# Attention stage: x's update split between ScalarE and GpSimd, with the order of the stage's instructions rewritten

## What was changed

The bias and the residual are taken apart. ScalarE reads PSUM, adds the bias and writes `xs`; GpSimd then adds the residual tile to `xs` in place. TensorE's next product in those banks waits for ScalarE's part alone. The orders of all pieces on the four engines are rewritten, and an iteration now spans up to eight tiles' numbers.

```diff
@@ pe_a
-            wait(pe, x_done[0], t)
-            wait(pe, x_done[1], t)
+            wait(pe, x_out[0], t)
+            wait(pe, x_out[1], t)
@@
-        def dve_x(dve, t, k, d):
-            ...
-            wait(dve, cow_mm, t + 1)
-            dve.scalar_tensor_tensor(x_view(t, d), x_psum(d), cols[:, 4:5], xr_view(k, d), ALU.add, ALU.add).then_inc(x_done[d], 1)
+        def act_x(act, t, d):
+            wait(act, cow_mm, t + 1)
+            act.activation(x_view(t, d), x_psum(d), ACT.Identity, bias=cols[:, 4:5]).then_inc(x_out[d], 1)
+
+        def pool_x(pool, t, k, d):
+            ...
+            wait(pool, x_out[d], t + 1)
+            pool.tensor_tensor(x_view(t, d), x_view(t, d), xr_view(k, d), ALU.add).then_inc(x_done[d], 1)
@@ act_iteration, new order
+            gelu(t-5, 0), x(t-6, 1), x(t-6, 0), z(t-4), squares(t-1, 1), raw(t-1, 1), exp(t-3),
+            square2(t-4), centered(t-4), t(t), scale(t-1), gelu(t-4, 1), squares(t, 0),
+            scores_t(t-2), raw(t, 0), rrep(t-4)
@@ dve_iteration, new order
+            p2(t-4, 2), p2(t-4, 3), max(t-3), shift(t-3), tn2(t-5), p1(t-2, 0), z1(t-4),
+            gated(t-5, 0), gated(t-5, 1), var1(t-1), p1(t-2, 1), p1(t-2, 2), sum(t-3),
+            reciprocal(t-3), attn(t-3), p1(t-2, 3), p2(t-3, 0), var2(t-4), p2(t-3, 1)
@@ pe_iteration, new order
+            z1(t-4), a(t-5), g(t-4), center(t-4), t(t), out(t-5, 0), out(t-5, 1), cow(t-5),
+            scores_t(t-2, 0), var2(t-4), scores_t(t-2, 1), qkv(t, 0), scores_t(t-2, 2),
+            scores_t(t-2, 3), av(t-3, 0), av(t-3, 1), scores(t-2), av(t-3, 2), rstd2(t-4),
+            av(t-3, 3), qkv(t, 1)
@@ pool_iteration
-            rstd2(t-4), bias(t-1), rstd1(t)
+            rstd2(t-6), bias(t-3), x(t-7, 1), rstd1(t-2), x(t-7, 0)
@@ run
-            for t in range(TILES + 5 - 1):
-                iteration(eng, t, t % RING, [0 <= t - s < TILES for s in range(5)])
+            for t in range(TILES + 8 - 1):
+                iteration(eng, t, t % RING, [0 <= t - s < TILES for s in range(8)])
```

More of the change, by code:

```diff
@@ L487, in attention_block @@
         qkv_mm, squares_out, raw_out = [[sem(f"{n}{g}") for g in range(2)] for n in ("qkv_mm", "squares_out", "raw_out")]
+        x_out = [sem(f"x_out{d}") for d in range(2)]
         gelu_out = [sem(f"gelu_out{e}") for e in range(2)]
@@ L828, in xr_view @@
             return xr[k % 2][:, 4 * d:4 * d + 4, :]
-        def dve_x(dve, t, k, d):
+        def act_x(act, t, d):
+            wait(act, cow_mm, t + 1)
+            act.activation(x_view(t, d), x_psum(d), ACT.Identity, bias=cols[:, 4:5]).then_inc(x_out[d], 1)
+        def pool_x(pool, t, k, d):
             if isinstance(t, int):
-                dve.wait_ge(xr_in[k % 2], 32 * (t // 2 + 1))
+                pool.wait_ge(xr_in[k % 2], 32 * (t // 2 + 1))
             else:
-                dve.wait_ge(xr_in[k % 2], (t - k % 2) * 16 + 32)
-            wait(dve, cow_mm, t + 1)
-            dve.scalar_tensor_tensor(x_view(t, d), x_psum(d), cols[:, 4:5], xr_view(k, d), ALU.add, ALU.add).then_inc(x_done[d], 1)
+                pool.wait_ge(xr_in[k % 2], (t - k % 2) * 16 + 32)
+            wait(pool, x_out[d], t + 1)
+            pool.tensor_tensor(x_view(t, d), x_view(t, d), xr_view(k, d), ALU.add).then_inc(x_done[d], 1)
         def pool_rstd1(pool, t):
@@ L861, in pe_iteration @@
         def pe_iteration(pe, t, k, tiles):
+            if tiles[4]:
+                pe_z1(pe, t - 4)
+            if tiles[5]:
+                pe_a(pe, t - 5)
+            if tiles[4]:
+                pe_g(pe, t - 4, (k - 4) % RING)
+                pe_center(pe, t - 4, (k - 4) % RING)
             if tiles[0]:
                 pe_t(pe, t, k)
+            if tiles[5]:
+                pe_out(pe, t - 5, 0)
+                pe_out(pe, t - 5, 1)
+                pe_cow(pe, t - 5, (k - 5) % RING)
             if tiles[2]:
+                pe_scores_t(pe, t - 2, 0)
+            if tiles[4]:
+                pe_var2(pe, t - 4)
+            if tiles[2]:
+                pe_scores_t(pe, t - 2, 1)
+            if tiles[0]:
+                pe_qkv(pe, t, k, 0)
+            if tiles[2]:
+                pe_scores_t(pe, t - 2, 2)
                 pe_scores_t(pe, t - 2, 3)
@@ L877, in pe_iteration, with act_iteration @@
             if tiles[0]:
-                pe_qkv(pe, t, k, 0)
-            if tiles[3]:
-                pe_z1(pe, t - 3)
-            if tiles[4]:
[L882 to L891, removed]
-            if tiles[1]:
[L893 to L905, removed]
+                pe_qkv(pe, t, k, 1)
+        def act_iteration(act, t, k, tiles):
+            if tiles[5]:
+                act_gelu(act, t - 5, 0)
+            if tiles[6]:
+                act_x(act, t - 6, 1)
+                act_x(act, t - 6, 0)
+            if tiles[4]:
+                act_z(act, t - 4)
+            if tiles[1]:
+                act_squares(act, t - 1, 1)
+                act_raw(act, t - 1, (k - 1) % RING, 1)
             if tiles[3]:
@@ L908, in act_iteration @@
             if tiles[4]:
+                act_square2(act, t - 4)
                 act_centered(act, t - 4)
-                act_square2(act, t - 4)
+            if tiles[0]:
+                act_t(act, t, k)
             if tiles[1]:
-                act_squares(act, t - 1, 1)
+                act_scale(act, t - 1, (k - 1) % RING)
             if tiles[4]:
                 act_gelu(act, t - 4, 1)
-            if tiles[1]:
-                act_raw(act, t - 1, (k - 1) % RING, 1)
-                act_scale(act, t - 1, (k - 1) % RING)
+            if tiles[0]:
+                act_squares(act, t, 0)
@@ L918, in act_iteration, with dve_iteration @@
             if tiles[2]:
                 act_scores_t(act, t - 2)
+            if tiles[0]:
+                act_raw(act, t, k, 0)
             if tiles[4]:
                 act_rrep(act, t - 4)
-            if tiles[0]:
-                act_t(act, t, k)
+        def dve_iteration(dve, t, k, tiles):
             if tiles[4]:
-                act_gelu(act, t - 4, 0)
+                dve_p2(dve, t - 4, (k - 4) % RING, 2)
+                dve_p2(dve, t - 4, (k - 4) % RING, 3)
             if tiles[3]:
-                act_z(act, t - 3)
@@ L929, in dve_iteration @@
-        def dve_iteration(dve, t, k, tiles):
-            if tiles[1]:
-                dve_p1(dve, t - 1, (k - 1) % RING, 1)
-            if tiles[4]:
[L933 to L936, removed]
-            if tiles[2]:
[L938 to L974, removed]
+                dve_max(dve, t - 3)
+                dve_shift(dve, t - 3)
+            if tiles[5]:
+                dve_tn2(dve, t - 5)
+            if tiles[2]:
+                dve_p1(dve, t - 2, (k - 2) % RING, 0)
+            if tiles[4]:
+                dve_z1(dve, t - 4, (k - 4) % RING)
@@ new lines, in dve_iteration @@
+            if tiles[5]:
+                dve_gated(dve, t - 5, 0)
+                dve_gated(dve, t - 5, 1)
+            if tiles[1]:
+                dve_var1(dve, t - 1)
+            if tiles[2]:
+                dve_p1(dve, t - 2, (k - 2) % RING, 1)
+                dve_p1(dve, t - 2, (k - 2) % RING, 2)
+            if tiles[3]:
+                dve_sum(dve, t - 3)
+                dve_reciprocal(dve, t - 3)
+                dve_attn(dve, t - 3)
+            if tiles[2]:
+                dve_p1(dve, t - 2, (k - 2) % RING, 3)
@@ new lines, in dve_iteration, with pool_iteration @@
+            if tiles[3]:
+                dve_p2(dve, t - 3, (k - 3) % RING, 0)
+            if tiles[4]:
+                dve_var2(dve, t - 4)
+            if tiles[3]:
+                dve_p2(dve, t - 3, (k - 3) % RING, 1)
+        def pool_iteration(pool, t, k, tiles):
+            if tiles[6]:
+                pool_rstd2(pool, t - 6)
+            if tiles[3]:
+                pool_bias(pool, t - 3, (k - 3) % RING)
+            if tiles[7]:
+                pool_x(pool, t - 7, (k - 7) % RING, 1)
+            if tiles[2]:
+                pool_rstd1(pool, t - 2)
+            if tiles[7]:
+                pool_x(pool, t - 7, (k - 7) % RING, 0)
@@ L978, in sp_iteration @@
                 sp_xa(sp, t + 1, k + 1)
-            if tiles[4]:
-                sp_xr(sp, t - 4, k - 4)
+            if tiles[5]:
+                sp_xr(sp, t - 5, k - 5)
         def run(eng, iteration):
-            for t in range(TILES + 5 - 1):
-                iteration(eng, t, t % RING, [0 <= t - s < TILES for s in range(5)])
+            for t in range(TILES + 8 - 1):
+                iteration(eng, t, t % RING, [0 <= t - s < TILES for s in range(8)])
         block = ctx.enter_context(nc.Block())
```

## What the kernel has to compute

```python
    z = z @ wout.T + bout
    t = z + t
    tn2 = _ln(t, ln2g, ln2b)
    a = tn2 @ w1.T + b1
    g = t @ w2.T + b2
    m = a * gelu(g) @ w3.T + b3
    t = m + t
    y = t.transpose(0, 2, 1).reshape(b, c, h, w)
    out = einsum('bchw,oc->bohw', y, cow) + cob + res_long
...
    for _ in range(3):
        t = relu(conv(x, w1) + b1)
        x = x + (conv(t, w2) + b2) / 3
```

## Baseline

| what | value |
|---|---|
| median of 3 runs | 1152.56 us (1150.67 to 1153.24) |
| profiled execution, its own time | 1151.02 us |
| its span | 1149.2 us |
| VectorE, TensorE, ScalarE, GpSimd busy | 91%, 94%, 57%, 44% |
| granted TensorE clock, mean | 0.989 |
| last instruction of x's update begins | 605.3 us |

### Profiler output for the unedited kernel

How to read it: one execution, slowest core, us unless ns; L and a number is a source line. 1 busy time by engine, 2 the same in 40 slices (tenths; PEclk the granted TensorE clock), 3 DMA queues, 4 the chain that set the end, 5 groups by cost and what they waited for, 6 DMA issues and landing times. The chain is left out here.

```text
span 1149.2 us, 20990 instructions
## 1 busy us (share of the span) xinstructions
PE 1076.2 (94%) x7238; PEld 603.5 (53%) x7238; DVE 1044.5 (91%) x1481; ACT 652.1 (57%) x1525; POOL 506.8 (44%) x416
## 2 busy tenths in 40 slices
PE   3269999999999999999978999999999999999996
PEld 3156777777877777778743333333333333333331
DVE  5459999999999999999967999999999999999996
ACT  4567889888888888888632233252233332342332
POOL 5134555445544554455314345344344444444340
PEclk9999999999999999999997999999999999999998
DMA  8110111111111111110000000030000200030003
GB/s 305 48 36 20 38 36 32 29 38 38 29 30 38 38 29 36 32 38 12 19 19 1 1 1 1 1 74 2 1 1 16 58 1 1 1 74 1 1 1 74
DMA packets 87544, 35.83 MB, mean 31 GB/s; under 512 B 70209, under 2 KB 86850, under 8 KB 86930
## 3 DMA queue, kind: packets, MB, share of 16 engines
q1 hardware_dynamic: 85634, 33.81, 11.0%
q10 hardware_dynamic: 1040, 0.35, 0.2%
q0 software_dynamic: 768, 0.33, 0.1%
HBM read 26.09 MB, written 8.39 MB: 30 GB/s over the span
## 5 line engine op out<-in xcount | busy, mean ns | idle before, releaser
L1082 PE MATMUL acc<-mixed,cwp 128*128 128x512 f32 x768 | 355.4, 608 | 4.4 <-DVE mixed L1143 2.9
L1100 ACT ACTIVATE y<-acc,cols 128x1024 f32<-128x1024 f32 x96 | 110.3, 1209 | 271.9 <-PE acc L1092 271.9
L1082 PEld LDWEIGHTS acc<-mixed,cwp 128*128 128x128 f32 x768 | 139.9, 191 | 218.6 <-issue 202.2
L1092 PE MATMUL acc<-mixed,cwp 64*64 64x512 f32 x1536 | 184.2, 600 | 0.0
L842 POOL TENSOR_TENSOR rstd<-var,half 128x8 f32<-128x8 f32 x32 | 80.7, 2522 | 216.8 <-DVE var L733 216.8
L522 DVE TENSOR_TENSOR prod<-qkv 128x1024 f32<-128x1024 f32 x128 | 155.6, 1219 | 7.6 <-POOL qkv L738 7.3
L532 DVE TENSOR_TENSOR prod<-attn,qkv 128x1024 f32<-128x1024 f32 x128 | 155.1, 1236 | 1.1
L1142 POOL TENSOR_TENSOR mixed<-xs 128x256 f32<-128x256 f32 x92 | 74.1, 806 | 159.9 <-DVE xs L1131 159.9
L1108 DVE TENSOR_TENSOR y<-y,acc 128x512 f32<-128x512 f32 x192 | 119.9, 681 | 18.0 <-ACT y L1100 17.8
L564 PE MATMUL cb<-consts,prod 128*128 128x128 f32 x1024 | 133.3, 279 | 0.0
L1116 DVE TENSOR_TENSOR y<-y,acc 128x512 f32<-128x512 f32 x192 | 124.4, 685 | 8.8 <-PE acc L1092 6.4
(11 more groups left out here) (172 smaller groups left out, 1537.8 us busy)
## 6 DMA issues: line engine op xcount, KB each, us to landing
xs<-in_x SPq DMA_DIRECT2D x4, 2048.0 KB, 16.4
xa<-in_x SPq DMA_DIRECT2D x32, 256.0 KB, 2.7
xr<-in_x SPq DMA_DIRECT2D x64, 128.0 KB, 2.9
out_y<-xs SPq DMA_DIRECT2D x32, 256.0 KB, 4.6
cw<-in_L_conv_w POOLq DMA_DIRECT2D x2, 144.0 KB, 3.9
consts<-in_consts ACTq DMA_DIRECT2D x1, 192.0 KB
group<-in_consts SPq DMA_DIRECT2D x1, 64.0 KB
w1n<-in_L_conv_w ACTq DMA_DIRECT2D x1, 64.0 KB
```

The costliest lines, as they stand in the source:

```text
L1082: pe.matmul(psum[PSUM_PAIR[v, q, j]][i][:, :, :], weights(v, i, j).rearrange("p n o -> p (n o)"), mixed[v][i][:, s0:s0 + WIDE, j, :], star ...
L1092: m = pe.matmul(psum[PSUM_PAIR[v, q, j]][i][out, :, :], edge_weights(v, i, j)[rows, :], mixed[v][i][rows, s0 + near:s0 + near + WIDE, j, : ...
L1100: act.activation(pairs(y[i][q][:, :, :]), m1, ACT.Identity, bias=cols[:, (6, 8)[v]:(7, 9)[v]]).then_inc(m1_out[i][q], 1)
```

## On the chip

Run time went up by 0.61%.

The changed kernel takes 1159.23 us (median of 5 runs, 1157.37 to 1159.94) against 1152.56 us: the ratio is 1.0061, with a 95% interval of 1.0049 to 1.0073. It is slower by 6.7 us. The forecast was 1133 us.

The account below looks back on a forecast made before the run. The prediction took VectorE to bound the attention stage, before and after, with ScalarE within 0.2 us of it. 32 tiles at 0.8 us save 26 us: 1152.5 - 26 + 6 = 1132.5, rounded to 1133 us, range 1120 to 1150.

Parts of the forecast that it names:

- VectorE bounds the kernel: it is busy 97.1 of 100 us: Steady attention stage: VectorE sets the 16.28 us tile period, idle about 0.5 us in it.
- TensorE waits 0.76 us a tile for z1 alone, so it has room too: Attention stage: TensorE idles 0.76 us a tile for z1, so it has room and does not bound.
- A tile sheds about 0.8 us on VectorE: Two x updates leave VectorE, each freeing a 0.40 us slot; its work falls from 15.8 to 15.0 us a tile.
- ScalarE at 14.8 us, GpSimd at 10.1 us of work a tile: Attention tile: two ScalarE copies at 0.35 us raise 14.1 to 14.8; two GpSimd adds at 0.86 raise 8.4 to 10.1.
- the forecast's way to a slower kernel: Attention stage: ScalarE's in-order waits for TensorE make the period 16.9 us, ending near 1175 us; chance of slower 0.10.
- I give back about 6 us: Pipeline ends: longer filling and draining, plus the last tile's two dependent steps, cost about 6 us.

## Looking back

### Why the prediction was wrong

**The main cause.** In the attention stage TensorE was the bound, before and after. Its list of matmuls fills the whole period, 16.28 us a tile before and 16.46 us after, and what VectorE sheds becomes waiting or goes into longer instructions. These runs show it. With the split of x's update made in the old order, so that TensorE's list stayed as it was, the kernel took 1152.12 us against 1152.4, measured beside it: no gain at all. With 16 of a tile's 32 matmuls that add up the scores left out, the kernel before fell to 1141.04 us and the changed one to 1144.64 us. And with two groups of matmuls swapped in the changed kernel and nothing else, it rose to 1164.22 us.

**Why it got slower rather than staying equal.** The new order strings TensorE's groups of matmuls differently, and the same matmuls take 0.18 us a tile longer. Read from the two traces, the loss lies at one group, g (the product t @ w2.T, weights of 64x128). Before, g stands behind the second half of qkv, of the same weight shape, and its weight load starts 0.21 us ahead of its matmuls, under those of qkv: the two groups take 0.97 + 0.95 = 1.92 us, where they take 1.07 + 1.06 = 2.13 us with groups of other shapes behind them. After, g stands behind a (tn2 @ w1.T), of the same shape too, but the only group between z1 and itself. VectorE's update behind z1 (bias and residual added, not ScalarE's z copy), which g reads, ends 0.88 us after a has begun; g's load starts 0.12 us later, only 0.03 us ahead of g's matmuls, and a and g take 1.03 + 1.06 = 2.09 us, of 2.12 apart. So the old pair saves 0.21 us and the new one 0.03, and that difference is the 0.18. Each of the two orders has one more such pair, cow and t before, center and t after, and both of these save 0.16 us.

In all four traces with g behind a (the changed kernel, and it with matmuls, with GpSimd's add or with both cut down) the load starts 0.85 to 0.87 us after the start of that update, even where TensorE stood idle for it (with half of the score matmuls left out, by 0.18 and 0.27 us); that the update holds the load is therefore well supported, but no run moved the update alone, so the share of the 0.18 us that it explains is read and not tested.

In the trace the 0.18 us a tile is 5.4 us from the first tile's z copy to the last one's; 1.1 us more come at the filling and 1.8 us at the draining of the pipeline, a part of them perhaps from a lower granted clock there. That the length depends on the order is shown by the swap of g and the group behind it, center (1164.22 us, 16.46 to 16.64 us a tile), which undoes both pairs of the new order.
The Trainium skill, "TensorEngine Tiling (Array Packing)", section "Key Properties", says that changing the tiling mode, and not just the tile, drains TensorE. The trace agrees in direction: a center group takes 0.48 us when its own weight shape follows and 0.59 us when another does. But a takes 1.03 us with its own shape behind it and 1.06 us with another, since g's load came late.

**"VectorE bounds the kernel: it is busy 97.1 of 100 us."** This is the step that failed, with the next. The same row showed TensorE at 100.00 of 100 us, and by the runs above that was true saturation. VectorE was a near second: with the matmuls that add up the scores halved, the kernel before settled at 15.86 us a tile with VectorE 99% busy. The high share of VectorE was therefore no proof that it was the bound; its own bound lay 0.42 us under the period.

**"TensorE waits 0.76 us a tile for z1 alone, so it has room too."** The 0.76 us is idle time of the weight load, which lies under the matmuls of the group before: those were still streaming 0.07 us past the load's start. The weight load of the same group, center, shows the same 0.76 us in the changed kernel, where it waits for nothing that the profile shows. So a wait in the row of weight loads is not by itself a wait of TensorE. It is not always free either: the changed kernel's 0.71 us before g's load also lies under matmuls, and there it cost g its early load.
The Trainium skill, "Perfetto Trace Analysis", section "Identifying the Most-Contended Engine", calls matmul busy time a bad measure of how close TensorE is to its limit, and points to the share of the weight loads and to the rate of useful work. By the share of the weight loads, 75.5% before would have meant room for TensorE and VectorE as the first engine to relieve; the runs decide otherwise here, since removing matmuls paid and removing VectorE's work did not.

**"A tile sheds about 0.8 us on VectorE."** Right in size as an issue slot, but half of it was eaten at once: the product beside GpSimd's first add takes 1.65 to 1.73 us instead of 1.22. With that add cut to one column the product was back at 1.23 us and the kernel still took 1158.20 us, so the collision is real and costs next to nothing while TensorE bounds (1.0 us of 1159.23, within the runs' spread).
The Trainium skill, "SBUF — State Buffer", section "SBUF: two separate sides", says that VectorE (with two SBUF inputs) and GpSimd (with an operation that reads SBUF) take a shared port pair as an exclusive lock for a whole instruction. The trace agrees nearly: the product started 0.08 us after the add and was longer by 0.43 us, where the add still had 0.57 us to run; in the next tile it was 0.51 of 0.65 us. A blocked VectorE instruction shows as a longer one, not as idle time, and this is most of why VectorE's busy share hardly fell: it was 95.9 of 100 us with the whole add and 93.1 with the add on one column.

**ScalarE at 14.8 us, GpSimd at 10.1 us of work a tile.** ScalarE measured 90.3% of 16.46, which is 14.9 us. Its two copies cost 0.45 us each where 0.35 was estimated. GpSimd measured 9.5 us: its adds took 0.65 to 0.73 us each where 0.86 was forecast, and its bias add 3.02 us instead of 3.43. Neither sets the period; the forecast's way to a slower kernel, ScalarE's waits adding up to a period of 16.9 us, named the wrong engine.

**"I give back about 6 us" for filling and draining.** Measured: 2.9 us. The smaller miss, and an overestimate.

**What stays open.** With half of the matmuls that add up the scores left out, the new order stops at 16.0 us a tile, about 0.15 us above the old order, so the new order with the split would not have paid even with fewer matmuls; the split in the old order with fewer matmuls was not tried. In that kernel a ring of VectorE and GpSimd closes: 10.16 us of VectorE's work without a wait, then 5.83 us for GpSimd's power and bias add, 15.99 us together. With the port collision removed as well that ring has 0.27 us of waiting in it, and the kernel still took 1143.67 us, 15.97 us a tile. What closes the second ring was not isolated. Not tried either is the new order with g further behind z1, which by the reading above should take the 0.18 us a tile back.

### What to carry to other kernels

Before taking work off an engine at 97%, lay out the starts of TensorE's groups over one period and add up the slots: if they fill the period without a hole, TensorE is the first candidate for the bound, though the weight-load row shows waits; taking a few matmuls out tests it. When reordering a pipeline whose TensorE is full, price the list by its neighbours, since the same matmuls took between 16.28 and 16.64 us a tile depending on which group follows which. A pair of the same weight shape saved 0.16 to 0.21 us here, but only 0.03 where the second group's weight load had to wait for another engine's result; so look at how far its operand's producer stands ahead of it. Moving 0.8 us a tile off VectorE, the second engine, was worth nothing here while TensorE was not relieved.

### What the runs showed of the hardware

- Order alone changes TensorE's time: two groups of equal weight shape back to back are shorter, if the second's weights can be loaded under the first. A group of 8 matmuls of 64x64 weights and 256 columns takes 0.48 to 0.49 us ahead of its own weight shape and 0.59 to 0.60 us ahead of another; a group of 4 with 64x128 weights and 512 columns takes 0.95 us between qkv and out, where its load starts 0.21 us ahead of its matmuls, and 1.06 us between a and center, where the load comes 0.03 us ahead.
- A weight load held by a semaphore wait started 0.11 to 0.12 us after the end of the VectorE instruction that it waited for (z's update ahead of g, in the changed kernel and with half of the score matmuls left out).
- A GpSimd add of 128x256 elements that reads SBUF twice lengthened a concurrent VectorE product with two SBUF inputs from 1.22 to 1.65 to 1.73 us; the same add of 128x4 elements (0.22 us) lengthened it by 0.01 us.
